# A graph layer with gathered neighbours: gathers led by three tiles, table stores by half batches, reciprocal roots begun by a GpSimd power

## What was changed

Four parts. The aggregation of a step's first tile is done two steps ahead and that of its second tile one step ahead, in the order 1, 0, so that tile 4 is aggregated in step 0 of the main program and tile 5 in step 1; in the last steps the first tile goes back to one step ahead. The float16 table is stored every 4 tiles. The two weight sets q1 and g2 (three pieces) are split beside the mix stage and no longer between the table's tiles. The table's reciprocal roots start from a GpSimd power and take one Newton step instead of an integer guess and three.

```diff
-        lv = sb("lv", [P, LN_MOST])
+        lv = sb("lv", [P, TILES])
+        lpow = sb("lpow", [P, TILES])
...
-        ORDER = ["trans", "split", "l1 0", "gelu 0", "hot 0 0", "combT", "combcopy", "q", "loadxn", "qexp", "l1 1",
+        ORDER = ["trans", "split", "l1 0", "gelu 0", "hot 1 0", "combT", "combcopy", "q", "loadxn", "qexp", "l1 1",
                  "gelu 1", "bias2", "store", "accbias", "gin1", "l2 0", "norm", "relu", "recip", "l1 2", "add 0",
-                 "gelu 2", "hot 0 1", "l1 3", "gelu 3", "l2 1", "spread", "l1 4", "add 1", "norm2", "qsplit",
-                 "gelu 4", "l2 2", "add 2", "hot 0 2", "agg 0 0", "loadxa", "out", "ln2", "agg 0 1", "l2 3", "add 3",
-                 "hot 1 0", "agg 0 2", "l2 4", "h 0", "tok", "l1 5", "tokT", "gelu 5", "toksplit", "add 4", "l1 6",
-                 "hot 1 1", "hot 1 2", "gelu 6", "agg 1 0", "router", "weigh", "l2 5", "l1 7", "add 5", "agg 1 1",
-                 "l2 6", "agg 1 2", "gelu 7", "add 6", "h 1", "l2 7", "add 7"]
+                 "gelu 2", "hot 1 1", "l1 3", "gelu 3", "l2 1", "spread", "l1 4", "add 1", "norm2", "qsplit",
+                 "gelu 4", "l2 2", "add 2", "hot 1 2", "agg 1 0", "out", "ln2", "agg 1 1", "l2 3", "add 3",
+                 "hot 0 0", "agg 1 2", "l2 4", "h 1", "tok", "l1 5", "tokT", "gelu 5", "toksplit", "loadxa", "add 4", "l1 6",
+                 "hot 0 1", "hot 0 2", "gelu 6", "agg 0 0", "router", "weigh", "l2 5", "l1 7", "add 5", "agg 0 1",
+                 "l2 6", "agg 0 2", "gelu 7", "add 6", "h 0", "l2 7", "add 7"]
...
-        AHEAD = {"a": 1, "p": 1, "g": 0, "m": -1}
+        AHEAD = {"a": 2, "p": 1, "g": 0, "m": -1}
...
+        TAIL_FROM = LOOP_FROM + 2 * TURNS
+        def lead(key, arg, n):
+            ahead = AHEAD[STAGE[key]]
+            second = key in ("hot", "agg", "h") and arg[0] == "1"
+            if STAGE[key] == "a" and (second or (isinstance(n, int) and n > TAIL_FROM)):
+                ahead -= 1
+            return ahead
...
+                    if isinstance(n, int) and n == TAIL_FROM and ahead == AHEAD["a"]:
                         continue
...
-        EARLY_W = 3
+        EARLY_W = 1
...
-            for b in range(LBATCHES + 1):
-                last = b == LBATCHES
-                sp.wait_ge(s_llo, ln_tiles(b))
...
-                sp.dma_start(ln_batch(table_d, b), rows16).then_inc(s_lout[b % 2], 16)
+            def store_table(first, stop):
+                sp.wait_ge(s_llo, stop)
...
+            halves_ = [(t, min(t + LB // 2, TILES)) for t in range(0, TILES, LB // 2)]
+            for first, stop in halves_[:8]:
+                store_table(first, stop)
+            load_w(1)
...
+            with sp.If(extra < 1):
+                for tile in range(2):
+                    indices(tile, 0, tile)
+            for first, stop in halves_[8:]:
+                store_table(first, stop)
...
+                for n, (first, stop) in enumerate(LN_GROUPS):
+                    if tile == first:
+                        pool.wait_ge(s_lv, n + 1)
+                        pool.tensor_tensor(out=lrs[:, first:stop], in0=lv[:, first:stop], in1=lpow[:, first:stop],
+                                           op=ALU.pow).then_inc(s_ly, 1)
...
                 if tile == 4 * LB - 1:
                     weight_lo(0)
-                elif tile == 5 * LB - 1:
-                    weight_lo(1)
-            weight_lo(2)
...
-            def rsqrt(v, y, t, inc, wait):
-                inc(dve.tensor_scalar(y.bitcast(I32), v.bitcast(I32), 1, None, ALU.logical_shift_right))
+            def sharpened(v, y, t, inc, wait):
+                inc(dve.tensor_tensor(t, y, y, ALU.mult))
                 wait()
-                inc(dve.tensor_scalar(y.bitcast(I32), y.bitcast(I32), -1.0, float(MAGIC), ALU.mult, ALU.add))
-                for _ in range(3):
-                    wait()
-                    inc(dve.tensor_tensor(t, y, y, ALU.mult))
...
+                inc(dve.scalar_tensor_tensor(out=t, in0=t, scalar=-0.5, in1=v, op0=ALU.mult, op1=ALU.mult))
+                wait()
+                inc(dve.scalar_tensor_tensor(out=y, in0=t, scalar=1.5, in1=y, op0=ALU.add, op1=ALU.mult))
                 wait()
```

More of the change, by code:

```diff
@@ L256, in gps_layer @@
         s_lx = [sem(f"ln_x_loaded{n}") for n in range(LBATCHES + 2)]
+        s_lv, s_ly = sem("ln_variance"), sem("ln_power")
         s_lzero, s_lstat = sem("ln_last_cleared"), sem("ln_stats")
@@ L362, in step @@
                     key, *arg = name.split()
-                    ahead = AHEAD[STAGE[key]]
+                    ahead = lead(key, arg, n)
                     s = n + ahead
                     if isinstance(n, int) and not (BESIDE_STEPS if STAGE[key] == "a" else 0) <= s < STEPS:
+                        continue
+                    if isinstance(n, int) and n == TAIL_FROM and ahead == AHEAD["a"]:
                         continue
@@ L373, in main_program @@
                     step(turn * 2 + (LOOP_FROM + b), b)
-            for n in range(LOOP_FROM + 2 * TURNS, STEPS + 1):
+            for n in range(TAIL_FROM, STEPS + 1):
                 step(n, n % 2)
@@ L382, in gps_layer @@
             PIECES.append(PIECES[-1] + len(sources))
-        EARLY_W = 3
+        EARLY_W = 1
         BESIDE = {6: ["loadxa 0", "hot 0 0"], 13: ["agg 0 0"], 14: ["hot 0 1"], 23: ["agg 0 1", "loadxa 1"],
                   24: ["hot 1 0"], 33: ["agg 1 0"], 34: ["hot 1 1"], 43: ["agg 1 1"]}
[L389 to L392, removed]
+        FIRST_E = 4
+        for n, at in enumerate([None, 0, 2, 7] + [min(LB * (n - FIRST_E + 1) + 2, TILES - 1) for n in range(FIRST_E, len(weights))]):
+            for i in range(PIECES[n + 1] - PIECES[n] if n else 0):
+                for key, j in (("hi", at + 2 * i), ("lo", at + 2 * i + 2)):
                     BESIDE.setdefault(min(j, TILES - 1), []).append(f"{key} {n} {i}")
+            if n:
+                BESIDE.setdefault(min(at + 5, TILES - 1), []).append(f"load {n} 0")
         def mix_program(eng, tile_fn, weight_fn, stage_fn):
@@ L498, in _ @@
             sp.dma_start(control[:, :, :], ctl_d.rearrange("(o t) c -> o t c", o=1)).then_inc(s_ctl, 16)
-            for b in range(LBATCHES + 1):
-                last = b == LBATCHES
-                sp.wait_ge(s_llo, ln_tiles(b))
-                rows16 = ltab[0:LAST_ROWS, b % 2, 0].rearrange("p h c -> p (h c)") if last else \
-                    ltab[:, b % 2].rearrange("p t h c -> p t (h c)")
-                sp.dma_start(ln_batch(table_d, b), rows16).then_inc(s_lout[b % 2], 16)
[L506 to L510, removed]
+            def store_table(first, stop):
+                sp.wait_ge(s_llo, stop)
+                b = first // LB
+                if stop == TILES:
+                    rows16 = ltab[0:LAST_ROWS, b % 2, 0].rearrange("p h c -> p (h c)")
+                    sp.dma_start(table_d[first * P:N, :], rows16).then_inc(s_lout[b % 2], 16)
+                else:
+                    rows16 = ltab[:, b % 2, first % LB:first % LB + stop - first].rearrange("p t h c -> p t (h c)")
+                    sp.dma_start(table_d[first * P:stop * P, :].rearrange("(t p) c -> p t c", p=P),
+                                 rows16).then_inc(s_lout[b % 2], 16)
             def start_of(tile):
@@ L517, in segment, with indices @@
                 return dram[bass.ds(start, SEG)].rearrange("(p j) -> p j", p=P)
-            extra = sp.value_load(most[0:1, 0:1], min_val=0, max_val=MAX_EXTRA)
[L521 to L525, removed]
+            def indices(tile, r, u):
+                start = start_of(tile)
+                if not (isinstance(r, int) and r == 0):
+                    sp.wait_ge(s_gath[u], r * (16 * J))
+                    sp.sem_inc(s_gate, 1)
+                    sp.wait_ge(c_rel.sem, tile - 1)
+                    sp.sem_inc(s_gate, 1)
+                sp.dma_start(idx_stage[:, u, :], segment(src_d, start)).then_inc(s_idx[u], 16)
+                sp.dma_start(dst_stage[:, u, :], segment(dst_d, start)).then_inc(s_dstl[u], 16)
+            halves_ = [(t, min(t + LB // 2, TILES)) for t in range(0, TILES, LB // 2)]
+            for first, stop in halves_[:8]:
+                store_table(first, stop)
+            load_w(1)
+            sp.wait_ge(s_most, 1)
+            extra = sp.value_load(most[0:1, 0:1], min_val=0, max_val=MAX_EXTRA)
+            with sp.If(extra < 1):
[3 more added lines that the diff above has]
+                store_table(first, stop)
+            for b in range(2):
+                sp.wait_ge(s_lout[b], 16 * sum(first // LB % 2 == b for first, _ in halves_))
+            sp.sem_inc(s_table, 1)
             with sp.If(extra > 0):
-                table_complete()
                 with sp.Fori(0, TILES) as tile:
@@ L543, in _ @@
                         sp.sem_clear(s_xout)
[L546 to L555, removed]
-            sp.sem_inc(s_rest, 1)
[L558 to L563, removed]
+                for tile in range(2):
+                    indices(tile, 0, tile)
```

(37 more changed lines are left out.)

## What the kernel has to compute

```python
xn = _layernorm(x)                                   # x: 6250 x 256 float32, 106250 edges sorted by dst
agg = segment_sum(xn[src], dst, 6250)
h = relu(((1 + eps) * xn + agg) @ W1 + b1)
gnn = h @ W2 + b2
q, k = elu(xn @ wq + bq) + 1, elu(xn @ wk + bk) + 1  # 8 heads of 32
v = xn @ wv + bv
kv, k_sum = einsum('blhd,blhe->bhde', k, v), sum(k)
mix = (einsum('blhd,bhde->blhe', q, kv) / (einsum('blhd,bhd->blh', q, k_sum) + 1e-6)) @ wo + bo
x = x + gnn + mix
tok = _layernorm(x)
# mixture of 8 experts, the best 2 of each row weigh in:
x = x + tok + sum(combine[:, e] * (gelu(tok @ w1[e] + b1[e]) @ w2[e] + b2[e]) for e in range(8))
```

## The kernel as it stood

| | before |
|---|---|
| median of 3 runs | 1337.31 us (1337.12 to 1344.14) |
| profiled execution | 1341.31 us, span 1339.3 us |
| mean granted TensorE clock | 0.969 |
| busy PE / PEld / DVE / ACT / POOL | 88 / 77 / 70 / 53 / 66% of the span |
| gathers (L633): first and last start | 79.1 us and 1242.6 us, 882 of them |
| gathers: idle before them | 273.7 us "issue", 54.2 us behind PE L883 |
| PE busy in 200 to 225 us, and 225 to 250 us | 12.79 us (clock 0.64), and 18.28 us (clock 0.67) |
| PE busy in 250 to 300 us | 49.18 us |
| PE busy in 1260 to 1339 us | 68.84 us (clock 0.88) |
| chain that ended last | POOL 47%, PE 23%, issue 20% |

### Profiler output for the unedited kernel

One profiled execution on the slowest core, in us unless ns is written; L12 is line 12 of the kernel. 1 busy time (PEld: TensorE's weight loads), 2 busy tenths in 40 slices (PEclk: granted clock), 3 DMA queues, 4 the chain that ended last, 5 costly groups with the idle time before them and its releaser, 6 DMA issues.

```text
span 1339.3 us, 27159 instructions
## 1 busy us (share of the span) xinstructions
PE 1182.3 (88%) x8447; PEld 1033.1 (77%) x8447; DVE 936.9 (70%) x3246; ACT 705.8 (53%) x1462; POOL 885.9 (66%) x958
## 2 busy tenths in 40 slices
PE   0079985999999999899999999999999999999997
PEld 0067774888888788788887887888878878887887
DVE  7356654678767777687677677876776787777753
ACT  2966562564455455445554464455544645564562
POOL 2867773077777777777777777777777777777100
PEclk9999996899999999899998999999989999999997
DMA  8575642044444444444444444444444444444100
GB/s 255 181 247 172 190 145 74 25 119 128 122 137 130 120 129 138 121 128 130 136 130 113 138 129 130 124 133 131 130 121 136 127 125 124 135 130 123 35 12 12
DMA packets 109904, 169.69 MB, mean 127 GB/s; under 512 B 31369, under 2 KB 81271, under 8 KB 109814
## 3 DMA queue, kind: packets, MB, share of 16 engines
q0 software_dynamic: 42400, 115.71, 29.8%
q10 hardware_dynamic: 31120, 29.30, 6.9%
q1 hardware_dynamic: 36294, 23.75, 5.9%
HBM read 149.49 MB, written 19.20 MB: 126 GB/s over the span
## 4 chain that ended last, share of the span: by engine, by line
POOL 47%; PE 23%; issue 20%; DVE 5%; ACT 3%; DMA 2%; POOLq 0%; SPq 0%; ACTq 0%; DVEq 0%
POOL ring L633 46%; PE bank L949 6%; PE bank L962 6%; PE bank L916 4%; PE bank L883 3%; PE bank L926 1%; DVE lstat L1233 1%; ACT lx L715 1%; DVE onehot L1271 1%; POOL ring L614 1%; PE bank L975 1%; PE bank L1074 1%; PE bank L903 1%; ACT ring L710 1%; DMA ring<-in_last_dst 0%
## 5 line engine op out<-in xcount | busy, mean ns | idle before, releaser
L633 POOL DMA_INDIRECT ring<-table_scratch,idx_stage x882 | 843.0, 956 | 328.2 <-issue 273.7
L962 PE MATMUL bank<-we,wkv 128*128 128x256 f32 (+1 forms) x2352 | 340.2, 295 | 8.2 <-DVE wkv L1342 6.2
L962 PEld LDWEIGHTS bank<-we,wkv 128*128 128x128 f32 (+1 forms) x2352 | 306.6, 194 | 26.3 <-issue 12.3
L949 PE MATMUL bank<-tokT,we 128*128 128x256 f32 (+1 forms) x2400 | 324.3, 287 | 0.0
L949 PEld LDWEIGHTS bank<-tokT,we 128*128 128x128 f32 x2400 | 303.3, 194 | 0.0
L883 PE MATMUL bank<-ring,onehot 128*128 128x512 f16 x882 | 216.1, 383 | 28.7 <-DMA ring<-table_scratch,idx_stage 25.7
L1342 DVE TENSOR_TENSOR wkv<-bank,wkv 128x512 fp32r<-128x512 f32 (+1 forms) x200 | 135.2, 676 | 136.7 <-ACT wkv L782 136.6
L776 ACT ACTIVATE bank<-bank,be 128x256 f32<-128x256 f32 (+1 forms) x400 | 160.4, 439 | 77.7 <-PE bank L949 77.2
L1383 DVE SCALAR_TENSOR_TENSOR area<-bank,comb,area 128x256 f32<-128x256 f32 (+1 forms) x392 | 168.9, 471 | 11.7 <-PE bank L962 11.6
L1271 DVE TENSOR_SCALAR onehot<-iota_h,dst_rel 128x128 f16<-128x128 f16 x882 | 159.6, 276 | 3.5
L883 PEld LDWEIGHTS bank<-ring,onehot 128*128 128x128 f16 x882 | 75.5, 98 | 109.2 <-issue 33.3
(11 more groups left out here) (149 smaller groups left out, 1523.0 us busy)
## 6 DMA issues: line engine op xcount, KB each, us to landing
ring<-table_scratch,idx_stage POOLq DMA_INDIRECT x882
area<-xn_scratch ACTq DMA_DIRECT2D x48, 256.0 KB
table_scratch<-ring SPq DMA_DIRECT2D x6, 1024.0 KB, 4.9
xn_scratch<-lx SPq DMA_DIRECT2D x6, 1024.0 KB, 5.3
area<-in_x ACTq DMA_DIRECT2D x24, 256.0 KB
out<-area ACTq DMA_DIRECT2D x24, 256.0 KB
lx<-in_x SPq DMA_DIRECT2D x5, 1024.0 KB, 13.3
stage_w<-in_we ACTq DMA_DIRECT2D x12, 256.0 KB, 3.2
```

The source lines that it names most:

```text
L633: pool.indirect_dma_start(out=ring[:, u, j, :].bitcast(F32), out_offset=None, in_=table_d.bitcast(F32), in_offset=bass.IndirectOffsetOnAxi ...
L949: last = pe.matmul(tokens(halves(bank_), s)[:, half], weight[:, wp, k, half * P:(half + 1) * P], tokens(act_parts[:, ap], s)[:, k], start= ...
L962: last = pe.matmul(halves(bank_)[0:r, t, :], act_parts[:, ap, k, t * P:t * P + r], weight[:, wp, k, :], start=n == 0, stop=n == len(pairs) ...
```

## Measured

New time over old: 1.0076, so slower.

The changed kernel takes 1347.46 us (median of 16 runs, 1343.21 to 1355.47), the kernel before 1337.28 us (16 runs, 1333.74 to 1344.14): a ratio of 1.0076, 95% interval 1.006 to 1.0091. It is slower by 10 us where 30 us of gain were forecast. Timed again on another chip, where the kernel before takes 1337.21 us, it took 1347.77 us, ratio 1.011 (1.0067 to 1.0153). Ratios and intervals are worked out from all runs, so they need not equal the ratio of the two medians. The profiled execution took 1351.76 us, its span is 1350.1 us; that of before is 1339.3 us. Both profiled executions ran some 4 us above their medians.

The account below looks back on a forecast made before the run. GpSimd's gathers were taken to set the pace, with TensorE close behind: 1337 - 26 - 5 = 1306 us by GpSimd, 1337 - 32 = 1305 us by TensorE. With some of either lost, it predicted 1307 us, range 1295 to 1320 us.

Parts of the forecast that it names:

- 30 us of gain: Whole kernel: the forecast fall from 1337 us to 1307 us.
- the GpSimd hole at the start of the main program: GpSimd stands 52.4 us until tile 4 is aggregated in the middle of step 1; about 26 us were to go.
- the sum by GpSimd: Whole kernel, with GpSimd's gathers setting the pace: 1337 - 26 - 5 = 1306 us.
- ScalarE's first scaling: Table's stage: was to start perhaps 2 us earlier for the shorter root.
- the mix stage about 4 us earlier: After the table's stage: the gathers and the mix stage were to begin about 4 us earlier.
- TensorE's bound of 1305 us: Whole kernel: TensorE keeps all its work and can lose only waits, 1337 - 32 = 1305 us.
- 32 us off for TensorE's waits: Whole kernel: at most 25.7 us of gather waits, the few waits outside that stretch and 4 us at the start.
- The stated risk: Steps: extra VectorE and ScalarE work delays TensorE over a microsecond a step, eats the gain and ends at 1340 us.

## Afterwards

### Why the prediction was wrong

**The hole in the gathers was filled in part, and the new order used up what that gave.** The prediction took the GpSimd hole at the start of the main program, 52.4 us, to be on the path to the end, and expected 26 us of it back. It shrank to 35.5 us. Tile 6's gathers began 20.5 us earlier (249.7 against 270.2 us), those of tile 7, after a second stall of 5.0 us, about 16 us earlier, and the last gather only 9.7 us earlier. But aggregating each step's first tile one step further ahead also means that at every point of TensorE's program one more tile must have been gathered, and a tile is 22.6 us of gathers. Before, the last long gather wait was for tile 47 and ended at 1223.0 us with 116.3 us of work behind it; after, it was for tile 46 and ended at 1191.4 us with 158.7 us behind it. TensorE's waits for gathers came to 25.7 us before (28.8 with the one at 1223.0 us, which the profile books as "issue") and to 26.7 us after. With the lead alone put into the kernel before, the hole shrank from 52.4 to 33.8 us and the time was the same: ratio 1.0006 (0.9986 to 1.0026). That it gains nothing is measured; that the earlier due time is the reason is worked out from the order and the gathers' pace. The failed step is the 26 us in the sum by GpSimd, 1337 - 26 - 5 = 1306 us: the earlier gathers were counted, but not their earlier due time, and it was taken for granted that a shift of the last gather is a shift of the end. After the change tile 48's last gather starts at 1232.9 us and its aggregation at 1274.5 us.

**The main cause of the 10 us lost is the GpSimd power.** The prediction let ScalarE's first scaling start about 2 us earlier "for the shorter root" and the mix stage about 4 us earlier. The first came true (20.7 against 22.3 us, a power on 8 columns), the second did not: the prediction gave the power no price, and did not ask where in GpSimd's queue it stands. The powers took 1.67, 2.90 and 4.32 us. The last had its input at 42.3 us and began at 47.67 us, behind the low parts of 16 tiles, and ScalarE stood 6.27 us for its result. From 24 to 82 us ScalarE waited 12.9 us for scales instead of 5.2. TensorE's mix stage began at 73.5 us instead of 69.6, and 5.5 us of delay had come up by the normalisation of step 0. With the power alone put into the kernel before, the time was 1343.6 us against 1337.2, ratio 1.0053 (1.0034 to 1.0073); with the power alone taken out of the changed kernel, 1342.65 us, ratio 1.0018 (0.9995 to 1.0041), against 1.0076 with it. The two agree: 0.5 to 0.6% of the 0.8%. The remaining 0.2% was not split by a run; the interval of the kernel without the power reaches down to no difference. The traces hint at where it may lie. From the normalised rows of step 0 to those of step 24, four profiled executions with the new order (two of them the changed kernel) took 1068.6 to 1073.8 us, and three with the old one 1061.9 to 1063.9. The new order is 4.7 us or more behind there, yet the timing of the lead alone shows no such loss, and the stores' and the weights' parts were never timed by themselves, so this stays open. The Trainium skill, "GPSIMD Engine Reference", section 3.1, gives an elementwise addition of two inputs about twice VectorE's time on GpSimd. No run here adds on both engines; the power agrees only in direction, and far beyond that factor, since on 25 columns it took 4.32 us and a VectorE product on them 0.19 us.

**The weights' and stores' parts saved the expected time for the gathers, where it did not count, and half of it for the mix stage.** The prediction had both begin about 4 us earlier. In the changed kernel without the power, the first gather starts at 74.8 us instead of 79.2 and the mix stage 2.2 us earlier. The 4.4 us of the gathers are worth nothing: the hole that follows ends when TensorE aggregates tile 4, whatever the time at which tiles 0 to 5 were gathered. Against the kernel with the lead alone, the gathers began 4.4 us earlier and those of tile 6 only 1.5 us (246.7 against 248.2). Hence too a late TensorE delays both: with the power alone, gathers of tile 6 started at 277.9 us instead of 270.2.

**TensorE's bound of 1305 us was nearly right as a floor, and wrong as a forecast.** The prediction took 32 us off for TensorE's waits. With only 17 of 18 gathers a tile, the kernel before took 1310.1 us (two executions) instead of 1339.7: no gather waits, and 44.0 us a step instead of 45.3. So the 30 us exist for a change that lowers GpSimd's time per tile; moving gathers earlier while asking for them earlier does not. They are not made as the bound had it. From step 2 to step 20, where 22.6 us were won, TensorE stood idle only 8.2 us less, because waits of 17.3 us for VectorE (4.1 us before) took much of the gathers' place, and the other 14.4 us came from the clock: the same 5726 matmuls were busy 759.7 us at a granted clock of 1.00 instead of 774.1 us at 0.98.

**The stated risk did not come true.** One-hots and weight pieces in other places were to cost TensorE over a microsecond a step. With 17 gathers, where no gather wait hides it, the changed kernel needs 791.6 us for 18 steps and the kernel before 792.3; its whole distance (5.6 us between medians of two executions each, 3.9 us between the profiled ones) is there by step 2 (7.1 us). With all 18 gathers the same 18 steps of the kernel with the lead alone are 9.4 us longer (824.3 against 814.9 us), half a microsecond a step: 7.9 us of idle time, most of it in longer gather waits, and 1.5 us of busy time. Its time as a whole is that of the kernel before.

### What to carry to other kernels

Work done further ahead is also due further ahead: before crediting a deeper lead, find the consumer's waits and ask whether what they wait for arrives earlier relative to its new place, not whether the producer's last item does. A hole of the producer that ends at a signal from the consumer is not filled by starting the producer earlier. When an operation is moved to another engine, price it there, and look at what stands before it in that engine's queue and who waits for its result.

### What the runs showed of the hardware

A power on GpSimd cost 1.67, 2.90 and 4.32 us for 8, 16 and 25 float32 columns on 128 partitions, about 0.16 us a column, (4.32 - 1.67) / 17.

A gather wait of 3 to 4 us often cost TensorE more than itself, because the granted clock fell to the lower level near its end. Behind 300 us the kernel before has 7 gather waits of 3.0 to 3.2 us, and the clock fell at 4 of them; the kernel after has 6 of 3.6 to 3.8 us, and it fell at 5. Windows of 10 us, kernel with the lead alone, whose wait of 4.06 us ended at 368.1 us, and one of them closer (the column before the last two is the granted clock):

```profile
355.00:365.00 10.00, 9.01 (x67) 7.49 (x65) 8.88 (x35) 3.65 (x8) 7.75 (x8) 1.00 0.39 101
365.00:375.00 10.00, 6.93 (x27) 5.47 (x28) 4.88 (x25) 2.80 (x8) 7.56 (x9) 0.55 0.48 136
375.00:385.00 10.00, 10.00 (x73) 8.68 (x71) 6.10 (x20) 3.69 (x6) 7.56 (x9) 0.94 0.45 132
```

```profile
366.00:367.00 1.00, 0.00 (x0) 0.00 (x0) 1.00 (x6) 1.00 (x1) 0.69 (x2) 0.50 0.76 225
```

Kernel before, whose wait of 3.14 us ended at 905.4 us and whose wait of 3.10 us ended at 995.5 us:

```profile
905.00:915.00 10.00, 9.58 (x67) 7.65 (x68) 7.60 (x35) 3.43 (x9) 7.56 (x9) 1.00 0.45 131
...
995.00:1005.00 10.00, 9.50 (x40) 8.13 (x41) 5.53 (x32) 2.14 (x6) 7.56 (x8) 0.53 0.37 108
```

In the rows with 0.55 and 0.94 the clock is at 1.2 GHz for about 10 us in all ((0.45 + 0.06) x 10 / 0.5). It fell at about 366 us, 2 us before the wait ended, so TensorE works at half its pace for some 8 us and loses, by this estimate, 4 us more behind a wait of 4. After the 3.14 us wait it did not fall, after the 3.10 us wait it did. With 17 gathers a tile there are no such waits and the clock stays at 2.4 GHz from 300 to 1200 us (granted clock 1.00, against 0.98 before); TensorE's busy time from step 2 to step 20 falls by 14.4 us for the same 5726 matmuls. The Trainium skill, "TensorE: Matmul & The Clock Gate", Part 1, states that the clock gate halves TensorE's clock when it has idled; the falls behind gather waits agree, and the 3.14 us wait without one shows that the length of a wait alone does not decide it.
